# Attention groups with the VectorE work moved into the projection units, and the sigmoid's high half copied in two pieces

## The edit

The key order is changed at its end, and the last split step of a group is step 15 and not 14. The projection units follow steps 9 and 13 and not 8 and 12. VectorE handles the weight blocks, the reciprocal and the normalisation in the units' steps; the low half of a split step is made one step later, ahead of that step's sum. ScalarE makes the high half in two pieces, the second behind the next sigmoid. In the start one value tile goes ahead of the global network's first layer, and weight block 5 is split ahead of the statistics of tiles 4 and 5. In the coupling stage the sums for the tile after the next go ahead of the coupling.

```diff
--- before.py
+++ after.py
@@ -35,15 +35,15 @@
 KV = [1, 5, 10]
 
 LAG = 4
-KEYS = [0, 7, 8, 1, 9, 10, 2, 11, 3, 12, 4, 13, 5, 14, 6, 15]
-SPLIT_MANY = [3, 6, 8, 10, 12, 14]
+KEYS = [0, 7, 8, 1, 9, 10, 2, 11, 3, 12, 4, 13, 5, 14, 15, 6]
+SPLIT_MANY = [3, 6, 8, 10, 12, 15]
 
 RAW_KT = 4
 DEN_KT = 6
 DCP_KT = 7
 RQ_KT = 11
 NORM_KT = 15
-UNIT_KT = [8, 12]
+UNIT_KT = [9, 13]
 WO_KT = [4, 12]
 NBLK = 2 * (NCH - PC)
 
@@ -641,12 +641,13 @@
                                start=True, stop=True)
             mm.then_inc(gmm_done, 1)
             value_tile(10)
+            value_tile(11)
             pe.wait_ge(gprd_done, 8)
             for oc in range(4):
                 mm = pe.matmul(bank[3][:, oc:oc + 1], gw1_sb[:, oc * 128:(oc + 1) * 128], one,
                                start=True, stop=True)
             mm.then_inc(gmm_done, 1)
-            value_tile(11)
+            value_tile(12)
             pe.wait_ge(gact_done, 5)
             pe.wait_ge(gw_in, 32)
             for oc in range(2):
@@ -655,7 +656,7 @@
                                    gw2_sb[:, kc * 256 + oc * 128: kc * 256 + (oc + 1) * 128],
                                    gch1[:, kc:kc + 1], start=(kc == 0), stop=(kc == 3))
             mm.then_inc(gmm_done, 1)
-            for s in range(12, 15):
+            for s in range(13, 15):
                 value_tile(s)
             pe.wait_ge(gact_done, 7)
             pe.wait_ge(rep_done, 6)
@@ -810,7 +811,8 @@
                                 ks = slice(64 * r, 64 * r + 64)
                                 mm = pe.matmul(acc(n, r)[64 * h:64 * h + 64, :],
                                                v16[ks, vo + 64 * h:vo + 64 * h + 64],
-                                               sx[ks, 512 * h:512 * h + 512], start=False, stop=False)
+                                               sx[ks, 512 * h:512 * h + 512], start=False,
+                                               stop=(kt == NKT - 1 and sx is sl))
                 else:
                     for h in range(2):
                         for r in range(2):
@@ -979,13 +981,12 @@
             low_half(1)
             value_weights(1)
             scales(1)
-            for kc in range(2, 5):
+            for kc in range(2, 6):
                 value_weights(kc)
             stats(4)
             stats(5)
             scales(2)
             low_half(2)
-            value_weights(5)
             value_weights(6)
             low_half(3)
             value_weights(7)
@@ -1248,10 +1249,10 @@
                         take_fill(f, c, 2)
                         split(pc + 9, g1_hl, 1024)
                         split(pc + 10, g1_hl, 1536)
-                        couple(f, c)
                         if f + 2 < NF:
                             sums(f + 2)
-                        else:
+                        couple(f, c)
+                        if f + 2 == NF:
                             qk_weights(0)
                             qk_weights(1)
                     else:
@@ -1346,7 +1347,7 @@
 
                 k = SPLIT_NO[i]
                 dve.wait_ge(sig_done, i + 1)
-                dve.wait_ge(shi_done, k + 1)
+                dve.wait_ge(shi_done, 2 * (k + 1))
                 dve.tensor_tensor(sig_hl[k % 2][1], sig[i % 8], sig_hl[k % 2][0],
                                   ALU.subtract).then_inc(slo_done, 1)
 
@@ -1371,29 +1372,35 @@
             dve.wait_ge(c2_done, 4 * NCY)
             dve.wait_ge(sp_done, 14 * NCY)
             dve.wait_ge(c4_done, NCY)
-            n_blk = 0
             for i in range(NG * NKT):
                 n, kt = i // NKT, i % NKT
                 pair, qc = n // NQT, n % NQT
                 units = PC <= pair + 1 < NCH
-                if qc < 2 and kt == 0 and units:
-                    if pair >= PC:
+                if i == 0:
+                    split_block(0, wqk[0], 0, 128)
+                if i > 0 and is_split(i - 1):
+                    sigmoid_low(i - 1)
+                sum_step(i)
+                if n > 0 and kt == RAW_KT:
+                    take_second(n - 1)
+                if units and kt == UNIT_KT[0]:
+                    if qc == 0:
                         dve.wait_ge(prj_done, units_upto(pair, 0))
-                    split_block(n_blk, wqk[qc], 0, 128)
-                    n_blk += 1
-                sum_step(i)
-                if is_split(i):
-                    sigmoid_low(i)
-                if n > 0:
-                    if kt == RAW_KT:
-                        take_second(n - 1)
-                    if kt == RQ_KT:
+                        split_block(2 * pair + 1, wqk[1], 0, 128)
+                    if qc == 2 and pair + 2 < NCH:
+                        dve.wait_ge(prj_done, units_upto(pair, 4))
+                        split_block(2 * pair + 2, wqk[0], 0, 128)
+                    qk_low(pair + 1, 2 * qc, acc(n - 1, 1), units_upto(pair, 2 * qc))
+                    if n > 0:
                         invert(n - 1)
-                    if kt == NORM_KT:
+                if units and kt == UNIT_KT[1]:
+                    if n > 0:
                         normalise(n - 1)
-                if units and kt in UNIT_KT:
-                    idx = 2 * qc + UNIT_KT.index(kt)
-                    qk_low(pair + 1, idx, acc(n - 1, 1 - idx % 2), units_upto(pair, idx))
+                    qk_low(pair + 1, 2 * qc + 1, acc(n - 1, 0), units_upto(pair, 2 * qc + 1))
+                if not units and kt == RQ_KT:
+                    invert(n - 1)
+                if not units and kt == NORM_KT:
+                    normalise(n - 1)
                 if pair == NCH - 1 and kt in WO_KT:
                     split_wo(2 * qc + WO_KT.index(kt))
                 if n == 1 and kt == 8:
@@ -1466,8 +1473,8 @@
             normal(3)
             value_high(3)
             value_high(4)
+            value_high(5)
             root(2)
-            value_high(5)
             high_half(2)
             normal(4)
             value_high(6)
@@ -1539,16 +1546,17 @@
             act.wait_ge(gmm_done, 1)
             act.copy(gcin, bank[2][:, 0:8]).then_inc(gact_done, 1)
             evict_values(10)
+            evict_values(11)
             act.wait_ge(gmm_done, 2)
             for oc in range(4):
                 act.activation(gch1[:, oc:oc + 1], bank[3][:, oc:oc + 1], AF.Gelu,
                                bias=gb1[:, oc:oc + 1]).then_inc(gact_done, 1)
-            evict_values(11)
+            evict_values(12)
             act.wait_ge(gmm_done, 3)
             for oc in range(2):
                 act.activation(gch2[:, oc:oc + 1], bank[2][:, oc:oc + 1], AF.Gelu,
                                bias=gb2[:, oc:oc + 1]).then_inc(gact_done, 1)
-            for s in range(12, 15):
+            for s in range(13, 15):
                 evict_values(s)
             act.wait_ge(gmm_done, 4)
             act.wait_ge(rep_done, 10)
@@ -1625,6 +1633,15 @@
                 n = pair * NQT + idx // 2
                 evict_qk(pair + 1, idx, acc(n - 1, 1 - idx % 2), units_upto(pair, idx))
 
+            def sigmoid_high(i, h):
+
+                k = SPLIT_NO[i]
+                hs = slice(h * 512, (h + 1) * 512)
+                if h == 0 and k >= 2:
+                    act.wait_ge(av_done, SPLIT_STEPS[k - 2] + 1)
+                act.wait_ge(sig_done, i + 1)
+                act.copy(sig_hl[k % 2][0][:, hs], sig[i % 8][:, hs]).then_inc(shi_done, 1)
+
             def sigmoid_step(i):
 
                 act.wait_ge(sc_done, i + 1)
@@ -1632,12 +1649,10 @@
                     act.wait_ge(av_done, i - 7)
                     act.wait_ge(asum_done, sums_upto(i - 8))
                 act.activation(sig[i % 8], ps[i % 2][:, :], AF.Sigmoid, scale=0.125).then_inc(sig_done, 1)
+                if i > 0 and is_split(i - 1):
+                    sigmoid_high(i - 1, 1)
                 if is_split(i):
-                    k = SPLIT_NO[i]
-                    if k >= 2:
-                        act.wait_ge(av_done, SPLIT_STEPS[k - 2] + 1)
-                    act.wait_ge(sig_done, i + 1)
-                    act.copy(sig_hl[k % 2][0], sig[i % 8]).then_inc(shi_done, 1)
+                    sigmoid_high(i, 0)
 
             def take_first(n):
```

## The program it belongs to

```python
xn = layernorm(x)                              # x: 8 x 2048 x 1024
# attention: 16 heads of 64, sigmoid in place of softmax
q, k, v = xn @ Wq.T, xn @ Wk.T, xn @ Wv.T
w = sigmoid(q @ k.T / 8)
w = w / (w.sum(-1) + 1e-6)
attn = (w @ v) @ Wo.T
# coupling: three cycles on xn
gf = global_net(xn.mean(1))                    # gelu 512, gelu 256, sigmoid 1
out = xn
for _ in range(3):
    tf = coupling_net(out)                     # gelu 1024, 512, 256, sigmoid 1
    c = 0.1 + adaptive_range * (0.7 * gf + 0.3 * tf - 0.5) * 2
    out = out + c * concat([p_r, -p_i, -o_r, o_i])   # twist of out's four quarters
return x + attn + out
```

## Where the time went without the edit

| what | us |
|---|---|
| median of 2 runs | 2124.04 (2123.48 to 2124.61) |
| profiled execution, its own time | 2129.02 |
| its span, slowest core / fastest core | 2127.0 / 2115.5 |
| TensorE matmul busy | 2070.7 (97%) |
| VectorE busy | 1497.7 (70%) |
| ScalarE busy | 1009.4 (47%) |
| 200 to 400 us (coupling): TensorE, VectorE, ScalarE busy of 200 us | 196.8, 105.2, 50.7 |
| 1000 to 1200 us (attention): TensorE, VectorE, ScalarE busy of 200 us | 199.6, 170.1, 140.1 |

### One profiled run, no edit

How to read it: one execution, slowest core, us unless ns; L and a number is a source line. 1 busy time by engine, 2 the same in 40 slices (tenths; PEclk the granted TensorE clock), 3 DMA queues, 4 the chain that set the end, 5 groups by cost and what they waited for, 6 DMA issues and landing times.

```text
span 2127.0 us, 52347 instructions; the slowest of 8 cores (2115.5 to 2127.0 us)
## 1 busy us (share of the span) xinstructions
PE 2070.7 (97%) x20060; PEld 1208.4 (57%) x20060; DVE 1497.7 (70%) x1985; ACT 1009.4 (47%) x1369; POOL 39.8 (2%) x21
## 2 busy tenths in 40 slices
PE   5999999999999999999999999999999999998999
PEld 2544888888888886444444444444444444443444
DVE  6573366666666665587888888888888888887332
ACT  4411122232222232476766666666667676764111
POOL 2300000000000000000000000000000000000000
PEclk9999999999999999999999999999999999999999
DMA  5722000000000020110010110110301001022543
GB/s 170 243 74 80 11 2 2 2 1 1 2 2 2 1 60 21 41 32 17 17 37 17 43 50 19 35 22 12 81 12 42 13 21 37 17 62 90 159 154 124
DMA packets 106180, 97.17 MB, mean 46 GB/s; under 512 B 46928, under 2 KB 88656, under 8 KB 105936
## 3 DMA queue, kind: packets, MB, share of 16 engines
q1 hardware_dynamic: 105520, 92.25, 14.9%
q0 software_dynamic: 416, 1.57, 0.2%
HBM read 68.37 MB, written 25.43 MB: 44 GB/s over the span
## 4 chain that ended last, share of the span: by engine, by line
PE 83%; DVE 11%; issue 4%; ACT 1%; DMA 1%; DVEq 0%; SPq 0%; ACTq 0%
PE sc L783 16%; PE accp L818 13%; PE accp L811 5%; PE accp L843 5%; PE accp L845 5%; PE accp L844 5%; PE sc L630 3%; PE sc L631 2%; PE sc L632 2%; PE accp L716 2%; PE accp L717 2%; PE accp L718 2%; PE sc L869 2%; PE sc L870 2%; PE sc L871 2%
## 5 line engine op out<-in xcount | busy, mean ns | idle before, releaser
L1342 DVE TENSOR_TENSOR slotB<-slotB 128x1024 f32<-128x1024 f32 x448 | 547.7, 1223 | 68.9 <-ACT slotB L1634 52.3
L1634 ACT ACTIVATE slotB<-sc 128x1024 f32<-128x1024 f32 x512 | 517.4, 1022 | 113.7 <-PE sc L783 102.1
L783 PE MATMUL sc<-slotC 64*64 64x512 f16 x6144 | 426.1, 378 | 4.7 <-ACT slotB L1634 2.2
L783 PEld LDWEIGHTS sc<-slotC 64*64 64x64 f16 x6144 | 183.5, 106 | 276.3 <-issue 207.7
L716 PE MATMUL accp<-slotB,slotC 128*128 128x256 f16 x768 | 209.2, 272 | 10.2 <-DVE slotB L1127 10.2
L718 PE MATMUL accp<-slotB,slotC 128*128 128x256 f16 x768 | 209.3, 273 | 0.0
L717 PE MATMUL accp<-slotB,slotC 128*128 128x256 f16 x768 | 209.3, 272 | 0.0
L818 PE MATMUL accp<-slotB 64*64 64x512 f32 x1472 | 190.5, 589 | 0.0
L1125 DVE CAST slotB<-slotB 128x512 f16<-128x512 f32 x168 | 70.9, 422 | 143.5 <-ACT slotB L1529 143.0
L843 PE MATMUL accp<-slotA,slotC 128*128 128x512 f16 x448 | 170.4, 380 | 0.0
L844 PE MATMUL accp<-slotA,slotC 128*128 128x512 f16 x448 | 169.8, 379 | 0.0
(11 more groups left out here) (200 smaller groups left out, 3291.0 us busy)
## 6 DMA issues: line engine op xcount, KB each, us to landing
slotC<-x SPq DMA_DIRECT2D x16, 512.0 KB, 5.1
v_d<-slotB SPq DMA_DIRECT2D x32, 256.0 KB, 2.5
slotB<-rc_d SPq DMA_DIRECT2D x64, 128.0 KB, 3.5
at_d<-slotB SPq DMA_DIRECT2D x64, 128.0 KB, 2.0
slotA<-at_d SPq DMA_DIRECT2D x16, 512.0 KB, 4.2
slotA<-x SPq DMA_DIRECT2D x16, 512.0 KB, 5.8
out<-slotA SPq DMA_DIRECT2D x16, 512.0 KB, 4.5
slotC<-wvT SPq DMA_DIRECT2D x8, 512.0 KB, 13.0
```

Of the source, the lines that this page charges most:

```text
L783: mm = pe.matmul(b[64 * r:64 * r + 64, 512 * h:512 * h + 512], kx[hs, ks], qx[hs, qs], start=first, stop=final)
L1342: dve.tensor_tensor(asum[n % 2], asum[n % 2], sig[i % 8], ALU.add).then_inc(asum_done, 1)
L1634: act.activation(sig[i % 8], ps[i % 2][:, :], AF.Sigmoid, scale=0.125).then_inc(sig_done, 1)
```

## A guess before measuring

The prediction took TensorE, nearly all matmuls at full clock, to set attention's pace; 2124.0 - 5 - 4.5 - 2 - 2 = 2110.5 us, taken as 2111, 8 times in 10 between 2104 and 2120.

## Measured

Faster: a run takes 1.3% less time than it did.

| | before | after |
|---|---|---|
| median, us | 2126.31 (10 runs) | 2101.94 (11 runs) |
| ratio to before | | 0.9874, 95% interval 0.9836 to 0.9913 |
| span of the profiled run, slowest core | 2127.0 | 2100.6 |
| span, median of the 8 cores | 2117.9 | 2096.2 |

A forecast was written before the change was run, and what follows sets the result against it.

The forecast's parts named there:

- the sum: Whole kernel: attention 5 us, coupling 4.5, weight block 5 at the start 2, value tile 2, taken off 2124.0 us.
- TensorE does not wait for VectorE there: Attention, where VectorE runs back to back: unloading VectorE by moving reciprocal, normalisation and weight blocks brings next to nothing.
- The half copies take away a stall of 0.18 us in each group: Attention's split steps: two half copies with a sigmoid between them remove about 0.18 us, 28 times, 5 us at most.
- Reciprocal and normalisation in the units bring next to nothing: Attention: moved into units of 5.2 us they unload VectorE, but TensorE does not wait for it there.
- The sums ahead of the coupling, 4.5 us: Coupling's first layer: most of 5.8 us waiting in six places goes, part returns as a wait for the following split.
- The value tile ahead of the global network, 2 us: Start: a value tile of about 10 us covers the 2.1 us wait of the global network's first layer.
- Weight block 5 ahead of the statistics, 2 us: Start: value projection waits 6.2 us for weights' low halves; block 5 goes first, tiles' statistics slip behind, 2 us net.
- The strongest way to the other side: Attention units: VectorE's queue too late for low halves, each of 28 groups loses 0.7 us, ending at 2135 us.

## Afterwards

### Why the prediction was half wrong

The direction and most of the places were right, and the time, 2111 us with a range from 2104, was not: the kernel takes 2101.94 us, and the median core gains 21.7 us where the sum had 13.5. The gain is attention 8.8 us (forecast 5), coupling 6.8 (4.5) and start 6.1 (4), so that no single term makes the difference. The largest part of it, in attention, goes back to a false step, the others to sizes.

The main cause of the gain in attention, 8.8 us, is two moves: splitting the weight blocks inside the projection units instead of at step 0, and moving the last split step from 14 to 15. With these two alone the 24 groups of pairs 1 to 6 took 824.6 us, with the full change 824.4, before 832.6. The main cause in coupling is that the sums no longer stand behind the coupling operations: with this edit alone 6.7 us were gained there. In the start it is the value tile ahead of the global network: with this edit alone the first coupling layer started 4.5 us earlier.

- **"TensorE does not wait for VectorE there"**, where VectorE runs back to back: this is the step that failed, and by it the moves of VectorE's work were put at next to nothing. I took this from the list of waits, which shows none. With the blocks moved alone the 24 groups fell to 829.0 us, 3.6 less. The block keeps VectorE for 1.9 us just when it runs back to back, and the low half of step 3 came too late for its value product: the step took 1.59 us from one group of score matmuls to the next, against 1.32 in groups without a block.
- **The half copies take away a stall of 0.18 us in each group**, made where the whole copy of step 14 holds back the next sigmoid: stall and size right (0.19 us a group: 34.54 to 34.35), credit wrong. With whole copies and only the last split step moved to 15, groups without a weight block already took 34.35 us. Half copies with the low half a step later, behind the sum, took this stall away too, but brought longer ones. In the kernel after the half copies offset another stall of 0.16 us, which shows once the units stand behind steps 9 and 13: the full change with whole copies took 34.54 us a group.
- **Reciprocal and normalisation in the units bring next to nothing**: borne out. With only the blocks and the last split step moved, and the reciprocal, the normalisation, the units and the whole copies as before, attention had its whole gain.
- **The sums ahead of the coupling, 4.5 us**: the wait went as forecast, but no part of it came back as a later wait. 6.7 us were gained with this edit alone, 6.8 in the full change, and each of the six waits was worth 1.12 us where the idle time read 0.95.
- **The value tile ahead of the global network, 2 us**: mechanism right, size off, as the clock was left out; with this edit alone layer 1 started 4.5 us earlier (median of the undisturbed cores). Behind the idle 2.1 us the granted clock was 0.50 for some 6.5 us on core 0, which costs over 3 us more on that core; without the wait it stayed at 1.00. The Trainium skill, "TensorE: Matmul & The Clock Gate", section "What's actually happening", says that an idle TensorE falls to 1.2 GHz until it has been busy again; the trace agrees, with 0.50, the lower of the two levels of 1.2 and 2.4 GHz, behind an idle 2.1 us.
- **Weight block 5 ahead of the statistics, 2 us**: the first eviction of a value tile came 1.7 us earlier; nothing else of the change stands ahead of it. As forecast, not all of the gain was kept: a wait of the same 5.1 us stayed and moved on, to block 6.
- **The strongest way to the other side**, low halves too late in every group behind the units and 2135 us, did not come: no step behind a unit took longer than 1.32 or 1.51 us, as elsewhere. That a late low half stops TensorE is real: with half copies and the low half made one step later behind the sum, all else as before, the median core took 50.3 us longer and TensorE idled up to 2.0 us for a low half.

The prediction also puts attention at 905 to 2000 us; it ran from 875 to 1947 us on the median core, and nothing in the sum hangs on that.

The sum by what was measured: 1.7 + 4.4 + 6.8 + 8.8 = 21.7 us on the median core. No run here takes apart the 2.7 us that are left to the 24.4 us of the medians. Nor was the half copy tried with the low half ahead of the sum and the blocks at step 0, so the 50.3 us are not divided between the later low half and its place behind the sum.

### What to carry to other kernels

Where TensorE looks all but fully busy, measure the pitch between like groups of matmuls, step by step and kind by kind of group, and compare it with the smallest pitch of its kind: stalls of 0.16 and 0.27 us, in no list of waits, made 8 us here (832.6 to 824.4 us over 24 groups). Put an engine's occasional extra work (a weight block of 1.9 us) where the engine that it feeds has a long piece of its own, not ahead of a deadline; a low half made one step later, behind a sum of 1.1 us, cost 50 us over the kernel. And price a wait of TensorE of 2 us together with the slower clock that can follow it: in the start an idle 2.1 us went with 5.7 us lost on the same core.

### What the runs showed of the hardware

- A matmul of 256 columns is drawn 0.27 us long and repeats every 0.11 us, one of 512 columns 0.38 us and every 0.215; so a stall shorter than about 0.16 us leaves no idle time, and longer ones are shown too short. With stalls of 0.16 and 0.30 us in it, a group of the kernel before still reads 34.70 us busy of 34.80. The Trainium skill, "Perfetto Trace Analysis", section "Identifying the Most-Contended Engine", says that matmul busy time is not a good measure of how close a kernel is to its bound; the trace agrees.
- Idle times of 2 to 3.7 us at about 160 us were followed by a granted clock of 0.50 on all eight cores of the kernel before, for 3.4 us on some and 6.8 on others; in the kernel after no core shows one there. At 864 us, at the start of attention, seven of its eight cores have 3.4 us at 0.50, which one core of the kernel before had; it costs little, as the first four groups took 136.6 to 137.2 us on these seven and 136.5 on the eighth. With low halves late in attention, some of TensorE's idle times of 2.0 us were followed by 3.4 us at 0.50 and others not, 4 to 8 such stretches on a core and about 1.7 us lost by each.
- The same clock fell to 0.81 for 160 us on two to eight cores at the start of attention in some runs, in runs of the kernel before as well (cores 4 and 5 of one run at means of 0.983 and 0.982, 2144.7 and 2150.0 us, the others at 0.995 to 0.997 and 2114.4 to 2119.8 us), and came back to 1.00 while the matmuls went on as densely (on one core TensorE was busy 150.0 of 150 us at 0.81 and 149.8 of a later 150 us at 1.00).
